# Adding the experts' rows into the output by indirect accumulating transfers, job by job

### What is the reference?

```python
T = 1024; H = 512; I = 1408; E = 8; K = 2; IS = 704
x = hidden_states.reshape(-1, H)
logits = x @ gate_w
top_v, top_i = jax.lax.top_k(logits, K)
top_p = jax.nn.softmax(top_v, axis=-1)
combine = jnp.zeros((T, E), x.dtype).at[jnp.arange(T)[:, None], top_i].add(top_p)
g = jnp.einsum('th,ehi->tei', x, Wg)
u = jnp.einsum('th,ehi->tei', x, Wu)
d = jnp.einsum('tei,eih->teh', jax.nn.silu(g) * u, Wd)
expert_out = jnp.einsum('te,teh->th', combine, d)
shared = jax.nn.silu(x @ Sg) * (x @ Su) @ Sd
out = residual + expert_out + shared
```

### What does the change do?

The output is first written from `x_sb` (residual and shared experts) once, while job 0 starts. For every expert a list of 1280 entries (token number, weight) is formed in DRAM (`expert_orders`): the tokens that chose it come first, then the others with weight 0, and the 256 entries behind repeat the token numbers of the first 256 with weight 0. The list is written by 64 indirect transfers of 128 entries of 8 bytes. Each job's 320 entries are loaded when the job has ended; in the next job's chunks 3 to 6 VectorE forms the row numbers and scales `y_out` by the weights, and GpSimd adds the scaled rows into the output in DRAM with three indirect transfers that accumulate. The gather of 16 transfers, the weighted sums and the stores of the eight tiles behind the last job are gone. For the last job the scaling and the three transfers come behind its copy to `y_out`.

```diff
@@ -47,12 +47,14 @@
     AHEAD = 3
     JOBS = (T * K + E * (JR - 1)) // JR
     SLOTS = T * K + PAD
+    EROW = -(-T // JR) * JR
     EPS = 1e-5
     ATT_SCALE = float(DH) ** -0.5
     assert N == NM + 1 and L == DH and HG == DB
 
     x_tok = x.rearrange("b l d -> (b l) d").rearrange("(i p) d -> p i d", p=P)
-    out_tok = out.rearrange("b l d -> (b l) d").rearrange("(i p) d -> p i d", p=P)
+    out_rows = out.rearrange("b l d -> (b l) d")
+    out_tok = out_rows.rearrange("(i p) d -> p i d", p=P)
 
     with ExitStack() as ctx:
         def sb(name, shape, dt=F32):
...
@@ -218,7 +219,15 @@
         begun = take(JOBS + 1, E)
         job_n = take(JOBS + 1)
         job_t = take(JOBS + 1)
-        jobs = take(4, JOBS + 1).bitcast(I32)
+        jobs = take(5, JOBS + 1).bitcast(I32)
+        tok = take(TT)
+        e_at = take(E)
+        order_e = take(TT, E)
+        order_at = take(TT, E).bitcast(U32)
+        pair = slot_p.rearrange("p k i e -> p (k i e)").rearrange("p (i e two) -> p i e two", i=TT, e=E)
+        job_pair = take(JT, 2)
+        gate = take(JT + 1)
+        job_rows = take(JT).bitcast(U32)
         feat_flat = featT.rearrange("p c t -> p (c t)")
         hsT = [feat_flat[:, 0:NB * 4 * P].rearrange("p (c t) -> p c t", c=NB),
                work[:, 0:NB * 2 * P].rearrange("p (c t) -> p c t", c=NB),
...
@@ -556,11 +571,13 @@
                 sp.wait_ge(xgT_done, (j + 1) * JT)
                 load_rows(base)
 
-            def store(j, stored):
-                base = job_value(sp, 1, j, T * K - 1)
-                sp.wait_ge(D_evac, TT + j * JT + JT)
-                sp.dma_start(yd_dram[bass.ds(base, JFULL * P), :].rearrange("(i p) d -> p i d", p=P), y_out[:, 0:JFULL, :]).then_inc(stored, 16)
-                sp.dma_start(yd_dram[bass.ds(base + JFULL * P, JREST), :], y_out[0:JREST, JFULL, :]).then_inc(stored, 16)
+            def load_pair(j):
+                base = job_value(sp, 4, j, (E - 1) * EROW + EROW - JR)
+                sp.wait_ge(y_scaled, (j + 1) * JT)
+                sp.dma_start(job_pair[:, 0:JFULL, :],
+                             order_dram[bass.ds(base, JFULL * P), :].rearrange("(i p) w -> p i w", p=P)).then_inc(pair_loaded, 16)
+                sp.dma_start(job_pair[0:JREST, JFULL, :],
+                             order_dram[bass.ds(base + JFULL * P, JREST), :]).then_inc(pair_loaded, 16)
 
 
             count = job_count(sp)
@@ -569,20 +586,23 @@
             load_rows(job_value(sp, 1, 0, T * K - 1))
             load_job(0, WS, WS + AHEAD)
             next_rows(0)
+            for i in range(TT):
+                sp.wait_ge(D_evac, i + 1)
+                sp.dma_start(out_tok[:, i, :], x_sb[:, i, :]).then_inc(out_begun, 16)
             load_job(0, WS + AHEAD, NI + AHEAD)
             with sp.Fori(1, count) as j:
                 load_job(j, AHEAD, WS + AHEAD)
-                store(j - 1, y_stored)
+                sp.wait_ge(ordered, E * TT * 16)
+                load_pair(j - 1)
                 next_rows(j)
                 load_job(j, WS + AHEAD, NI + AHEAD)
-            store(count - 1, last_stored)
-            for i in range(TT):
-                sp.wait_ge(mixed, 2 * (i + 1))
-                sp.dma_start(out_tok[:, i, :], x_sb[:, i, :]).then_inc(stored, 16)
-            sp.wait_ge(stored, TT * 16)
+                sp.wait_ge(ext_copied, 16)
+            load_pair(count - 1)
+            sp.wait_ge(all_landed, 1)
+            sp.wait_ge(out_begun, TT * 16)
             sp.wait_ge(bc_stored, TT * 16)
             sp.wait_ge(over_zeroed, 16)
-            sp.wait_ge(last_stored, 32)
+            sp.wait_ge(ext_zeroed, E * 16)
 
         @block.gpsimd
         def _(pool):
@@ -633,6 +653,11 @@
             pool.wait_ge(decay_zero, 1)
             pool.dma_start(xs_dram[T * K:SLOTS, :].rearrange("(p r) d -> p (r d)", p=P),
                            decay.rearrange("p n t -> p (n t)")).then_inc(over_zeroed, 16)
+            EXT = EROW - T
+            order_e_rows = order_dram.rearrange("(e n) w -> e n w", e=E)
+            for e in range(E):
+                pool.dma_start(order_e_rows[e, T:EROW, :].rearrange("(p r) w -> p (r w)", p=P),
+                               decay[:, 0, 0:2 * EXT // P]).then_inc(ext_zeroed, 16)
 
             pool.wait_ge(lT_ready, 1)
             last_column(0, 0)
@@ -661,18 +686,50 @@
 
             pool.affine_select(out=tri, in_=ones, compare_op=ALU.is_gt, fill=0.0, base=0,
                                pattern=[[1, P]], channel_multiplier=-1).then_inc(cst_ready, 1)
+            pool.iota(tok, [[P, TT]], base=0, channel_multiplier=1, allow_small_or_imprecise_dtypes=True).then_inc(cst_ready, 1)
+            pool.iota(e_at, [[EROW, E]], base=0, channel_multiplier=0, allow_small_or_imprecise_dtypes=True).then_inc(cst_ready, 1)
             pool.wait_ge(slots_ready, 1)
             for i in range(TT):
                 for k in range(K):
                     pool.indirect_dma_start(out=xs_dram[0:T * K, :], out_offset=bass.IndirectOffsetOnAxis(ap=slot[:, k, i:i + 1], axis=0),
                                             in_=norm_tok[:, i, :], in_offset=None, bounds_check=T * K - 1).then_inc(scattered, 16)
 
-            pool.wait_ge(last_stored, 32)
-            for i in range(TT):
-                for k in range(K):
-                    pool.indirect_dma_start(out=y_got[:, i, k, :], out_offset=None, in_=yd_dram[0:T * K, :],
-                                            in_offset=bass.IndirectOffsetOnAxis(ap=slot[:, k, i:i + 1], axis=0),
-                                            bounds_check=T * K - 1).then_inc(got[i // 2], 16)
+            pool.wait_ge(order_ready, 1)
+            for e in range(E):
+                for i in range(TT):
+                    pool.indirect_dma_start(out=order_dram[:, :],
+                                            out_offset=bass.IndirectOffsetOnAxis(ap=order_at[:, i, e:e + 1], axis=0),
+                                            in_=pair[:, i, e, :], in_offset=None, bounds_check=E * EROW - 1).then_inc(ordered, 16)
+            pool.wait_ge(ordered, E * TT * 16)
+            pool.wait_ge(ext_zeroed, E * 16)
+            pool.dma_start(order_e_rows[:, T:EROW, 0:1], order_e_rows[:, 0:EXT, 0:1], allow_slow_non_contiguous=True).then_inc(ext_copied, 16)
+
+            pool.wait_ge(out_begun, TT * 16)
+            pool.wait_ge(jobs_ready, 1)
+            count = job_count(pool)
+
+            def add_job(j):
+                all_rows, all_added = (j + 1) * 2, j * (JT * 16)
+                tile_scaled = [(j + 1) * JT + t + 1 for t in range(JT)]
+                pool.wait_ge(cst_ready, 1)
+                if not is_int(j, 0):
+                    pool.wait_ge(gated, j * JT)
+                pool.wait_ge(rows_ready, all_rows)
+                if not is_int(j, 0):
+                    pool.wait_ge(added, all_added)
+                for t, (_, rows) in enumerate(JTILES):
+                    pool.wait_ge(y_scaled, tile_scaled[t])
+                    pool.tensor_tensor(gate[:, t:t + 1], ones[:, 0:1], ones[:, 0:1], ALU.mult).then_inc(gated, 1)
+                    pool.indirect_dma_start(out=out_rows[:, :],
+                                            out_offset=bass.IndirectOffsetOnAxis(ap=job_rows[0:rows, t:t + 1], axis=0),
+                                            in_=y_out[0:rows, t, :], in_offset=None, bounds_check=T - 1,
+                                            compute_op=ALU.add).then_inc(added, 16)
+
+            add_job(0)
+            with pool.Fori(1, count) as j:
+                add_job(j)
+            pool.wait_ge(added, count * (JT * 16))
+            pool.tensor_tensor(gate[:, JT:JT + 1], ones[:, 0:1], ones[:, 0:1], ALU.mult).then_inc(all_landed, 1)
 
         @block.vector
         def _(dve):
@@ -1009,11 +1066,28 @@
             link(dve.tensor_reduce(job_n, jtmp, AX_X, ALU.add))
             link(dve.tensor_tensor(job_n, job_n, job_c, ALU.subtract))
             link(dve.tensor_scalar(job_t, job_n, float(JLESS), None, ALU.is_gt))
-            dve.tensor_scalar(jobs[:, 0, :], job_e, float(E - 1), None, ALU.min)
+            link(dve.tensor_scalar(job_e, job_e, float(E - 1), None, ALU.min))
+            dve.scalar_tensor_tensor(jobs[:, 4, :], job_e, float(EROW), job_c, ALU.mult, ALU.add)
+            dve.tensor_copy(jobs[:, 0, :], job_e)
             dve.tensor_copy(jobs[:, 2, 0:1], job_in[:, E - 1:E])
             dve.tensor_copy(jobs[:, 3, :], job_t)
             link(dve.tensor_copy(jobs[:, 1, :], job_b))
             dve.engine_nop().then_inc(jobs_ready, 1)
+
+            dve.wait_ge(cst_ready, 6)
+            to_e = tok.unsqueeze(2).to_broadcast([P, TT, E])
+
+            def per_i(v):
+                return v.unsqueeze(1).to_broadcast([P, TT, E])
+
+            dve.tensor_copy(pair[:, :, :, 0], to_e)
+            link(dve.tensor_tensor(slot_e, slot_e, per_i(off), ALU.subtract))
+            link(dve.tensor_tensor(order_e, to_e, slot_e, ALU.subtract))
```

(72 more changed lines are left out.)

### What did one profiled run look like?

One profiled execution on the slowest core, in us unless ns is written; L12 is line 12 of the kernel. 1 busy time (PEld: TensorE's weight loads), 2 busy tenths in 40 slices (PEclk: granted clock), 3 DMA queues, 4 the chain that ended last, 5 costly groups with the idle time before them and its releaser, 6 DMA issues.

```text
span 1369.6 us, 20231 instructions
## 1 busy us (share of the span) xinstructions
PE 1240.4 (91%) x6638; PEld 974.0 (71%) x6639; DVE 922.2 (67%) x1381; ACT 722.9 (53%) x1736; POOL 89.5 (7%) x141
## 2 busy tenths in 40 slices
PE   4899999989899898989938999999999999999980
PEld 2477776767677676767725456698998989889870
DVE  5133359899898998989898982345566554566663
ACT  2355557677676766857664611244445444455550
POOL 4000000000000000000000004000000000000004
PEclk9999999999999999999968999999999999999995
DMA  6011020211102011020131006336465554657736
GB/s 228 18 39 28 17 90 27 88 27 46 58 15 89 25 61 42 14 100 5 62 127 63 0 6 232 93 116 187 132 205 176 165 173 145 192 174 219 229 116 203
DMA packets 153818, 138.15 MB, mean 101 GB/s; under 512 B 25138, under 2 KB 126820, under 8 KB 151588
## 3 DMA queue, kind: packets, MB, share of 16 engines
q1 hardware_dynamic: 150148, 125.22, 29.1%
q0 software_dynamic: 3616, 12.23, 2.7%
HBM read 122.54 MB, written 12.78 MB: 99 GB/s over the span
## 4 chain that ended last, share of the span: by engine, by line
PE 81%; DVE 10%; issue 3%; ACT 3%; DMA 1%; POOL 1%; DVEq 0%; POOLq 0%; ACTq 0%; SPq 0%
PE K L1369 12%; PE K L1377 12%; PE T L1550 10%; PE K L1550 10%; PE S L1558 8%; PE S L1387 4%; PE Y L1414 3%; PE S L1440 3%; PE R L1483 2%; PE Y L1558 2%; PE K L1323 2%; PE T L1431 2%; DVE work L795 2%; PE K L1431 2%; PE T L1355 2%
## 5 line engine op out<-in xcount | busy, mean ns | idle before, releaser
L1021 DVE TENSOR_TENSOR w_part<-ffn,w_part 128x1536 fp32r<-128x1536 f32 x91 | 159.9, 1757 | 91.0 <-ACT w_part L1273 90.6
L1369 PE MATMUL K<-work 128*128 128x257 f32 x768 | 182.2, 395 | 0.0
L1377 PE MATMUL K<-work 128*128 128x512 f32 x384 | 170.0, 592 | 0.0
L1162 ACT ACTIVATE work<-work 128x124 f32<-128x124 f32 x512 | 157.6, 390 | 18.2 <-DVE work L801 12.8
L1369 PEld LDWEIGHTS K<-work 128*128 128x128 f32 x768 | 148.3, 199 | 24.8 <-ACT work L1125 3.4
L1550 PE MATMUL T<-xgT,w_part 128*128 128x256 f32 (+1 forms) x1056 | 155.8, 297 | 3.4 <-DVE xgT L1027 3.3
L1550 PEld LDWEIGHTS T<-xgT,w_part 128*128 128x128 f32 x1056 | 148.6, 189 | 14.5 <-issue 6.1
L1550 PE MATMUL K<-xgT,w_part 128*128 128x256 f32 (+1 forms) x1056 | 155.1, 296 | 0.0
L1273 ACT CAST w_part<-ffn 128x1536 fp32r<-128x1536 f32 x91 | 134.1, 1476 | 27.6 <-PE Y L1558 27.3
L1550 PEld LDWEIGHTS K<-xgT,w_part 128*128 128x128 f32 x1056 | 145.8, 190 | 0.0
L801 DVE TENSOR_TENSOR_SCAN work<-work 128x2048 f32<-128x2048 f32 x32 | 141.4, 4420 | 0.9 <-ACT work L1162 0.3
(11 more groups left out here) (187 smaller groups left out, 1754.8 us busy)
## 6 DMA issues: line engine op xcount, KB each, us to landing
ffn<-in_L_ffn_Wg SPq DMA_DIRECT2D x91, 256.0 KB, 2.9
ffn<-in_L_ffn_Wu SPq DMA_DIRECT2D x91, 256.0 KB, 3.2
ffn<-in_L_ffn_Wd SPq DMA_DIRECT2D x91, 256.0 KB, 3.6
work<-bc_scratch SPq DMA_DIRECT2D x16, 1024.0 KB, 4.7
work<-in_ctx SPq DMA_DIRECT2D x32, 384.0 KB, 3.3
ffn<-slot_rows SPq DMA_DIRECT2D x9, 768.0 KB, 4.6
slot_outs<-y_out SPq DMA_DIRECT2D x8, 512.0 KB, 3.4
x_sb<-in_x SPq DMA_DIRECT2D x2, 1024.0 KB, 7.0
```

Source lines behind the costliest of these rows:

```text
L1021: dve.tensor_tensor(w_part[:, c % WS, 1, :, :], w_raw[:, c % WS, :, :], w_part[:, c % WS, 0, :, :], ALU.subtract).then_inc(w_low, 1)
L1162: act.activation(later(decay[:, n, :]), later(dt[:, m, :]), ACT.Exp, scale=A_sb[:, m, n:n + 1]).then_inc(decay_ready, 1)
L1369: ins = mm(KV[m % 2][:, 0:N], k_w_sb[:, c, m * P:(m + 1) * P], ctxT[:, p, c, 0:N], start=(c == 0), stop=(c == CB - 1))
L1377: ins = mm(KV[n % 2][:, :], ctxT[:, p, c, n * P:(n + 1) * P], v_w_sb[:, c, :], start=(c == 0), stop=(c == CB - 1))
```

### How fast was the old version?

| | |
|---|---|
| median of 3 runs | 1372.15 us (1371.55 to 1372.62) |
| profiled execution, its time and its span | 1371.44 us, 1369.6 us |
| granted TensorE clock, mean | 0.963 |
| TensorE (PE) busy | 1240.4 us, 91% |
| VectorE (DVE) busy | 922.2 us, 67% |
| ScalarE (ACT) busy | 722.9 us, 53% |
| GpSimd (POOL) busy | 89.5 us, 7% |
| chain that ended last | PE 81%; DVE 10%; issue 3%; ACT 3%; DMA 1%; POOL 1% |

### Faster or slower?

Run time went down by 1.2%.

The changed kernel takes 1354.82 us (median of four runs, 1354.44 to 1358.97) against 1372.38 us (four runs, 1371.55 to 1372.95): a ratio of 0.988, interval [0.9867, 0.9893], so 17.6 us are saved. The profiled execution was the slowest of its four, at 1358.97 us with a span of 1357.2 us; the other three had spans of 1352.7 to 1353.3 us.

A forecast was written before the change was run, and what follows sets the result against it. TensorE was taken to set the time inside the jobs (97.97 us busy of 100), with 38.9 us of tail behind its last products. 1372.15 - 21 saved in the tail + 1.5 added = 1352.7 us; range 1346 to 1366 us.

The forecast's parts named there:

- the new tail: Behind the last weight split's end at 1336.6 us: 12 us in place of 33.0 us, so 21 us saved.
- landing: At the end of the kernel: an accumulating transfer lands in 6 us, more if reading the output back slows it.
- the closing: At the very end of the kernel, behind the last accumulating transfer's landing: about 0.7 us.
- The main cause: Behind the last job: store, sixteen gathers, weighted sums and last store, 33.0 us behind 1336.6, are replaced, saving 21 us.
- the last weight split: Behind the last products, which end at 1330.7 us: VectorE's split until 1336.6 us, counted in the old 38.9 us tail.
- The issues: At the end of the kernel: three indirect transfers issued by GpSimd with their small gates, about 4.5 us.
- What was added ahead of the tail: From routing to the start of job 0: small VectorE operations and eight output stores cost 1.5 us; no wait for the list.
- The list of 64 small transfers: From about 840 to 923 us, 1.29 us each, plus some 7 us to land; SyncE wants them near 951 us.
- small VectorE operations and output stores: About seven operations between routing and shared experts' hidden rows, eight stores competing with weights at job 0's start: 1.5 us.
- Scaling in the jobs: Inside the jobs: VectorE's scaling, about 0.5 us for a chunk, fits in its idle third.
- VectorE's idle third: Inside the jobs: VectorE is busy only 66.08 us of 100, leaving room for the scaling.
- The strongest way to slower: Small writes of 2 us or more, list after 975 us, weights held up: over 25 us, about 1378 us; slower 0.10.

### Why was the prediction right in direction and range, and where its sizes were off?

The forecast was 1352.7 us within 1346 to 1366; measured were 1354.82 us, 17.6 us less than before instead of 19.5. The mechanism of the gain was right; terms of the new tail were mis-sized, and one loss ahead of it was left out. In the profiled execution, whose stages are told below, only 12.4 us were saved. That the median lies 2.1 us from the forecast is in part luck: a landing priced too dear covers part of what the closing cost.

**The main cause, which the forecast had.** After the last product, the old kernel stored the last job's rows, then had GpSimd issue 16 gathers one after another, 1.31 us apart, with the weighted sums and the stores behind them. With half of the gathers left out of the old kernel, the stretch from the first one to the end fell from 30.5 to 18.6 us and the time from 1371.69 to 1359.90 us; with all 16 and half the bytes it was still 28.1 us and 1367.74 us. The old tail was bound by the number of transfers issued in a row, and the change leaves three of them there; 21 accumulating and 64 list-forming ones stand beside TensorE's work. The tail behind the last weight split fell from 33.0 to 15.3 us, by 17.7 us. That is the gain.

**The new tail was forecast at 12 us and is 15.3 us.** Three terms were off, one of them the other way. The issues were put at 4.5 us, by the plain scatters, and took 6.1: an accumulating transfer holds GpSimd for 1.56 us, the same transfer without the addition for 0.99 us. The landing was put at 6 us and took 3.4, which hides 2.6 us of the miss. The closing was put at 0.7 us and took 5.2, the largest miss: GpSimd's DRAIN (an instruction of its queue at the end of the kernel), 4.99 us, begins once the landing is over, and the span ends behind it. Before, the DRAIN ended at 1366.0 us, ahead of the last store's issue, so it cost nothing. With the closing wait put on VectorE the DRAIN started early but still ended 3.7 us behind the landing. The traced tail was 2.0 us shorter, the time no different (1356.00 us). The forecast also named the last weight split as part of the old tail; the old store was issued beside it, and only in the new tail does it hold something up, the scaling, by 1.6 us. Accumulating transfers are a feature of GpSimd's path alone, as the Trainium skill's page "DMA: Bandwidth & Descriptors", section "SWDGE vs HWDGE vs iDMA", says; no run here tried another engine for them.

**What was added ahead of the tail was forecast at 1.5 us and was 5.3 us in the profiled execution.** The list of 64 small transfers was in time, as forecast: the last was issued at 927.4 us, the list had landed at 935 us, and SyncE wanted it at about 959 us. The forecast had 1.5 us for small VectorE operations and output stores; what it left out is what the list's transfers do to the others. Beside them, from 868 to 882 us, weight loads landed after 8 us instead of 3.6, and TensorE stood 2.17 us at the entry of the job loop, its clock granted at 0.97 and then 0.69 before it was back at 1.00. Job 0 took 3.8 us more. With the output stores moved away (1358.07 us), the loads were as late (9 to 12 us) and the wait was 1.52 us. With 48 of the 64 small transfers issued after the entry and the stores in place, loads landed after 5 to 6 us, the wait was 0.45 us and job 0 took 0.5 us more than in the old kernel. Three traces with both in place had waits of 2.17, 1.85 and 1.20 us. So the small transfers are the main cause as far as single traces show it; the stores by themselves account for no more than about 0.5 us. How small transfers slow the others isn't shown. The Trainium skill's page "DMA: Bandwidth & Descriptors", section "Specifications", says that a transfer below 512 B misses line rate, as the DMA engine reads, modifies and writes for it. The trace agrees on the rate: from 868 to 882 us the small transfers' packets moved 0.01 MB in 2.6% of the DMA engines' time, the weight and output traffic 3.34 MB in 103.6%, which is about eight times as much for the same time (an estimate; the 0.01 is rounded, so it may be 6 to 17 times). But 2.6% is little: what grew is the time of a packet of about 1 KB in the other queue, from 53 to 67 ns, and it was 54 ns with the 48 put off. That TensorE waited for its own instructions at the entry is my reading; the trace names no releaser. The instruction queue had one packet between 878 and 880 us in each trace: it took 0.9 us in the old kernel and with the 48 put off, and 1.0 to 2.4 us in the four others, but the longer packet did not always go with the longer wait.

How much of the 3.8 us the other executions paid isn't known. Three of four were 4 us faster than the profiled one at a mean clock of 0.973 instead of 0.967, and in another traced kernel with the same code up to the tail the wait was 1.20 us, the clock stayed at 1.00, and job 0 lost 1.3 us. An estimate: if the tail was 25.4 us from the last transposes in those three as well, their spans of 1352.7 to 1353.3 us leave 0.8 to 1.4 us added ahead of it, near the forecast's 1.5 us; then the miss in the median is mostly the tail's.

**Scaling in the jobs was said to fit in VectorE's idle third; it nearly does.** In the changed kernel VectorE scales a job's results in the job after it. Jobs 2 to 7 took 326.2 us instead of 325.0, and TensorE's weight loads waited 12 times instead of 4 for a split by VectorE. The idle third is an average over the job. My reading, not shown by a kernel without the scaling, is that it has no room where the next chunk's split stands directly ahead of its products. With overwriting instead of accumulating transfers both numbers stayed in one run, so the addition in the transfers isn't the cause.

**The strongest way to slower is real in one of its links.** It was that small writes take 2 us or more each, so that the list is late, SyncE holds back the weights of job 1, and accumulating transfers hold up those of every job. The writes took 0.97 us, one every 1.28 us, and the list was in time. With 48 of them put off until after the entry of the job loop the list was late: SyncE waited 8.8 us for it, TensorE 12.0 us for the weights behind it, and the kernel took 1369.34 us, 0.998 of the old one, so nearly all of the gain was gone. That the weights of every job are held up was not seen in the changed kernel: jobs 2 to 7 took 1.2 us more in all.

### What carries over to other kernels?

Count the indirect transfers that stand behind the last product: GpSimd issues them one after another, 1.3 us apart here for rows of 8 bytes, 1 KB and 2 KB alike, and 2.0 us apart where they accumulate. Moving them beside TensorE's work paid here though there are five times as many, but look at what small ones do to the weight loads beside them, and at the slack of whoever waits for them. When the tail has been cut, look at what was hidden behind it, GpSimd's DRAIN in this case, and price an accumulating transfer from a row of its own kind. One traced execution can be 4 us from the others of its kernel, so trace a stretch more than once before reading a difference of 1 us from it.

### What did the runs show of the hardware that was not expected?

- An accumulating indirect transfer of 128 rows of 2 KB keeps GpSimd for 1.56 us, a plain one to the same place 0.99 us.
- GpSimd's DRAIN took 4986 ns in three kernels in which everything had landed before it and the last transfers accumulated, and 7601 ns in the one in which they overwrote. Begun early, it took 10.6 us and ended 6.5 us behind the last accumulating issue. What sets its length stays open.
- Beside indirect writes of 8-byte entries, one every 1.28 us, weight loads of 256 KB landed after 8 to 10.5 us in four traces; with most of those writes put off and the output stores in place after 5 to 6 us, and after 3.6 us with neither. A packet of about 1 KB took 65 to 71 ns instead of 53 to 54 ns, though the small packets filled under 3% of the DMA engines' time.
- TensorE's granted clock fell between its two levels behind waits of 2.17 us (0.69) and of 1.85 us (0.83) at the entry of the job loop, and stayed at 1.00 in the kernels that waited 1.52, 1.20 and 0.45 us there.
